# Cross-attention: the layer-0 products of a group in two bursts of three key blocks in place of three bursts of two

## The edit

The products of a layer-0 group stand in two bursts instead of three. Key blocks 3, 4 and 5 of the group before now follow place 2 (key blocks 4 and 5 followed place 1), and key blocks 0, 1 and 2 of this group follow place 7 (they followed places 5 and 8, with key block 3).

```diff
-BURSTS = ({1: [("prev", 4), ("prev", 5)], 5: [("own", 0), ("own", 1)], 8: [("own", 2), ("own", 3)]},
+BURSTS = ({2: [("prev", 3), ("prev", 4), ("prev", 5)], 7: [("own", 0), ("own", 1), ("own", 2)]},
           {1: [("prev", 10), ("prev", 11)], 3: [("prev", 12)], 5: [("own", 0), ("own", 1)], 8: [("own", 2), ("own", 3)],
            11: [("own", 4), ("own", 5)], 14: [("own", 6), ("own", 7)], 16: [("own", 8), ("own", 9)]})
```

## The computation

```python
h = jnp.concatenate([x, latents], axis=1)                       # x: context, latents: the 256 rows
q = (latents @ q_w + q_b).reshape(b, k_len, NH, DH)
kv = (h @ kv_w + kv_b).reshape(b, p + k_len, NH, DH, 2)
kmat, v = (kv[..., 0], kv[..., 1])
attn = jnp.einsum('bkhd,bnhd->bhkn', q, kmat) / DH
attn = jnp.where(full_mask[:, None, None, :], attn, -jnp.inf)
attn = jax.nn.softmax(attn.astype(jnp.float32), axis=-1).astype(q.dtype)
attn_out = jnp.einsum('bhkn,bnhd->bkhd', attn, v).reshape(b, k_len, H)
attn_out = attn_out @ out_w + out_b + residual
```

## Where the time went without the edit

| what | value |
|---|---|
| time, median of 3 runs (lowest to highest) | 1931.68 us (1926.3 to 1935.2) |
| the profiled execution: its time, its span | 1935.8 us, 1934.1 us |
| mean granted TensorE clock | 0.948 |
| TensorE busy, share of the span | 1639.1 us, 85% |
| VectorE busy | 1470.9 us, 76% |
| ScalarE busy | 1251.0 us, 65% |
| GpSimd busy | 244.4 us, 13% |
| TensorE busy from 340 to 440 us, in attention 0 | 94.04 us of 100 |
| VectorE busy there | 69.29 us of 100 |
| ScalarE busy there | 69.76 us of 100 |

### Profiler output for the unedited kernel

The page is one execution under the profiler, slowest core; times in us unless marked ns, Lnnn a source line. Parts: engine busy times, 40 slices in busy tenths (PEclk is TensorE's granted clock), DMA queues, the critical chain, the costliest instruction groups (busy, mean ns, idle before and its releaser), DMA issues. The chain is left out here.

```text
span 1934.1 us, 39480 instructions
## 1 busy us (share of the span) xinstructions
PE 1639.1 (85%) x14756; PEld 745.7 (39%) x14756; DVE 1470.9 (76%) x1966; ACT 1251.0 (65%) x1856; POOL 244.4 (13%) x598
## 2 busy tenths in 40 slices
PE   6998599999857987179999999999999999999975
PEld 5665244444434654023333333333333333333324
DVE  3776567766536653489999999999999999999928
ACT  2333176666716651058888888888888888888870
POOL 2444211111141000100000000000000000000004
PEclk9999599999978998579999999999999999999997
DMA  5998455555342221312222222221222222222103
GB/s 161 273 297 231 98 111 108 111 111 111 76 146 70 101 84 33 95 28 39 40 40 40 40 40 40 39 40 38 40 40 40 39 40 39 40 39 40 30 15 96
DMA packets 231845, 151.89 MB, mean 79 GB/s; under 512 B 159749, under 2 KB 205317, under 8 KB 231638
## 3 DMA queue, kind: packets, MB, share of 16 engines
q1 hardware_dynamic: 225366, 133.21, 29.3%
q0 software_dynamic: 6272, 16.00, 2.7%
HBM read 106.21 MB, written 38.70 MB: 75 GB/s over the span
## 5 line engine op out<-in xcount | busy, mean ns | idle before, releaser
L1291 DVE TENSOR_REDUCE a_m_two<-a_psum 128x1 f32<-128x802 f32 (+1 forms) x1280 | 1172.1, 967 | 180.0 <-PE a_psum L1035 168.0
L1178 ACT ACTIVATE a_probs<-a_psum 128x1024 f32<-128x1024 f32 (+2 forms) x1376 | 1042.4, 806 | 273.4 <-PE a_psum L1072 175.9
L1035 PE MATMUL a_psum<-a_keys,a_queries 48*128 48x401 bf16 (+1 forms) x2560 | 491.6, 341 | 154.1 <-DVE a_m_two L1291 99.0
L1084 PE MATMUL a_psum<-a_probs,a_values 128*32 128x256 f32 (+1 forms) x8192 | 557.2, 387 | 0.1
L1072 PE MATMUL a_psum<-a_queries,a_keys 50*128 50x512 bf16 (+1 forms) x1664 | 406.0, 381 | 25.2 <-ACT a_probs L1178 22.0
L1035 PEld LDWEIGHTS a_psum<-a_keys,a_queries 48*128 48x128 bf16 (+1 forms) x2560 | 137.8, 94 | 514.2 <-DVE a_m_two L1291 262.9
L1084 PEld LDWEIGHTS a_psum<-a_probs,a_values 128*32 128x32 f32 (+1 forms) x8192 | 210.9, 109 | 241.5 <-issue 152.4
L1072 PEld LDWEIGHTS a_psum<-a_queries,a_keys 50*128 50x128 bf16 (+1 forms) x1664 | 112.2, 95 | 127.4 <-ACT a_probs L1178 83.6
L1068 PE MATMUL a_psum<-a_queries,a_keys 99*128 99x256 bf16 x768 | 125.8, 277 | 13.9 <-DMA a_queries<-mrows 7.5
L860 POOL COPY a_values<-a_values_in 128x104 f32<-128x104 f32 (+1 forms) x96 | 33.3, 347 | 817.3 <-PE a_psum L1084 789.5
L253 PE MATMUL proj_psum<-proj_w_v,proj_hT 128*128 128x64 f32 (+2 forms) x480 | 95.7, 344 | 0.0
(11 more groups left out here) (122 smaller groups left out, 915.9 us busy)
## 6 DMA issues: line engine op xcount, KB each, us to landing
a_keys<-kp SPq DMA_DIRECT2D x768, 26.0 KB
proj_hT<-in_ctxT SPq DMA_DIRECT2D x16, 800.5 KB, 9.1
mid_mask<-in_mask SPq DMA_DIRECT2D x16, 800.5 KB, 4.3
kp<-proj_pc_k SPq DMA_DIRECT2D x32, 288.0 KB, 4.6
a_keys<-kp SPq DMA_DIRECT2D x32, 288.0 KB
v<-proj_vals POOLq DMA_DIRECT2D x8, 768.0 KB, 4.9
a_keys<-kp SPq DMA_DIRECT2D x32, 192.0 KB
a_queries<-qp SPq DMA_DIRECT2D x32, 192.0 KB
```

The costliest lines, as they stand in the source:

```text
L1035: mm = nc.tensor.matmul(max_psum[:, k % 2, i, 0:fast.W], queries[slot][r0:r1, j, qb * P:(qb + 1) * P], keys[slot][r0:r1, j % KH, k0:k0 + f ...
L1084: mm = nc.tensor.matmul(out_psum[32 * j:32 * j + 32, :], values[G % 2][0:rows, fast.FIRST // P + kb, j % KH, :], probs_ring[0:rows, 2 * kb ...
L1178: nc.scalar.activation(probs_ring[0:rows, halves[0]:halves[-1] + 1, :], buf[0:rows, 0:len(halves), :], ACT.Exp).then_inc(probs_ready, 1)
L1291: dve.tensor_reduce(m_two[:, G % 2, jq, part:part + 1], max_psum[:, k % 2, :, 0:fast.W], AX.XY, ALU.max).then_inc(first_free, 1)
```

## Measured

Slower: a run takes 0.53% more time than it did.

The changed kernel takes 1941.78 us (median of 6 runs, 1938.31 to 1943.69) beside 1931.24 us before (6 runs, 1926.3 to 1935.2): 10.5 us more, ratio 1.0053 with a 95% interval of 1.0039 to 1.0068. Its profiled execution has a span of 1941.0 us, 6.9 us more than that of the kernel before, of which the profiled execution took 1935.8 us, 4.6 us over its median. From the first fill of attention 0 to its last product it takes 324.6 us (223.54 to 548.13) where the kernel before took 315.4 (227.22 to 542.64; its last products end there, not near 535 us). So the stage lost 9.2 us in these two executions; everything behind it differs by 1.4 us, and the stage began 3.7 us earlier, in code that is the same in both.

A forecast was written before the change was run, and what follows sets the result against it. TensorE's order was taken to set the pace at 9.60 us a group, with two loops close beside it reaching about 10.0 us; about 0.3 us more a group, 9 us over 32, gave 1940 us, range 1922 to 1955.

The forecast's parts named there:

- The sum: Attention 0: period rises by about 0.3 us, 9 us over 32 groups, saved burst included; nothing behind the stage hides it.
- the class of over 0.5% slower: Whole kernel time: the outcome of more than 0.5% slower than the kernel before, given chance 0.42.
- the one within 0.5%: Whole kernel time: the outcome within 0.5% of the kernel before, given chance 0.46.
- What a saved burst is worth: TensorE, attention 0: one burst fewer saves 0.25 us of entry and exit a group, 8 us in 32.
- ScalarE's turns through the two score buffers: Attention 0: four fills in a row pass through two buffers, TensorE waits for ScalarE; about 10.0 us a group.
- the stretch behind the burst after place 7: Attention 0: a three-block burst of about 1.5 us, covered by only one narrow exponential, then four fills in a row.
- The loop of the maxima: Attention 0, maxima stored and read back before the next first fill: 0.5 us longer a group, about 10.0 us.
- a slack of some tenths: Loop of the maxima before the change: 5.72 us from store to next first fill, TensorE waiting 0.32, so tenths at most.

## Afterwards

### Why the prediction was right, and where it was off

**The main cause.** The stage lost time because TensorE, which fills the two score buffers, and ScalarE, which reads them, now wait for each other. Merging the bursts left ScalarE dry behind each of them and took away the burst that used to stand after place 5, while ScalarE reads a wide fill. TensorE then waits 0.59 us before the fill of place 6, 0.29 us before that of place 2 and some 0.18 us before the first fill of a group. The undisturbed group went from 9.60 to 9.97 us, its mean over 29 groups from 9.74 to 10.09 us, which is 10.1 us beside the measured 10.5. With the second burst put back after place 5, still as one burst of three, the 0.59 us went and undisturbed groups took 9.79 to 9.83 us. With the exponentials cut to half their columns the changed order fell by 16.9 us to 1924.9 us and its group to about 9.4 us (the order before, with the same cut, fell by 10.0 us to 1919.59 and to 9.21), while moving the maxima's way through memory to another engine left the group at 9.96 us and the time at 1943.5 us.

**The sum, 9 us more for 1940 us, with no change hidden behind the stage.** Right: 1941.78 us, and what follows the stage took 1.4 us more in the profiled executions. The sum took 0.3 us a group although a loop of 10.0 us stands 0.4 over the 9.60 it started from; 0.37 was measured in undisturbed groups and 0.35 in the mean, so the closeness of the total is in part luck. The ratio of 1.0053 also falls just in the class of over 0.5% slower (chance 0.42) and not in the one within 0.5% (0.46), and its interval, 1.0039 to 1.0068, holds both.

**What a saved burst is worth: estimated 0.25 us a group.** Right in size, but it could not show in the time. By the starts, three bursts of 1.00 us against two of 1.44 save 0.12 us, and one entry less (0.32 us after a fill's start instead of 0.22) saves 0.10. With the exponentials cut short and the maxima sent to memory and back by GpSimd, undisturbed groups took 8.99 us in the changed order and 9.21 in the order before, with about as much waiting in either. The Trainium skill, page "TensorEngine Tiling (Array Packing)", section "Key Properties", states that changing the tiling mode drains TensorE; the trace agrees, as entry and exit of a burst of products with 32 columns a head cost 0.22 us together; that all of it is the drain is not shown.

**ScalarE's turns through the two score buffers come to about 10.0 us.** Right in size, 9.97. Its place was only partly foreseen: the prediction named the stretch behind the burst after place 7, where the trace has 0.18 and 0.29 us before the next group's fills of places 0 and 2; the largest wait, 0.59 us, is ahead of that burst, before place 6.

**The loop of the maxima: 0.5 us longer, and also about 10.0 us.** In this loop the row maxima of a group are turned by TensorE, copied, stored to memory and read back before the next group's first fill. The lengthening was 0.45 us: from the first fill to the store of the turned maxima it took 4.23 us before (492.79 to 497.02) and takes 4.68 us now (458.48 to 463.16). The whole loop is 9.37 us before and 9.82 us now, an estimate from the rows of both kernels. The 5.72 us from the store to the next first fill, from which a slack of some tenths was read, belong to a late group: its read-back was issued 4.08 us after the store, most others near 3.5. But this loop does not set the pace of the changed kernel: with store and read-back moved to GpSimd, and the read-back issued 2.80 us ahead of the first fill in place of 1.80, the group stays at 9.96 us. It lies just behind, and it took over as soon as the score buffers were eased: TensorE waited 13.2 us for it from 240 to 530 us with short exponentials and 10.3 us with the second burst after place 5, against 5.3 in the changed kernel; and with short exponentials the way over GpSimd took undisturbed groups from 9.4 to 8.99 us. The prediction had the second loop as a cause of equal rank; it is the one next in line. The Trainium skill, page "DMA: Bandwidth & Descriptors", section "Anatomy of one DMA — SWDGE (gpsimd) path", states a fixed cost of about 2 us for a transfer, most of it the confirmation that the last byte has landed; with GpSimd issuing, the read-back starts 2.00 us after the store (443.42 to 445.42), which agrees. The loop has two transfers in it; issued by SyncE, the read-back let the first fill start 1.64 us later (491.15 to 492.79).

**What stays open.** Whether any placing of two bursts of three is faster than the three bursts was not settled: the one other placing that was run, the second burst after place 5, took 1951.24 us. That the lower clock in that run followed from the long waits is read from their order in the trace, not shown by an experiment. The order before with the maxima over GpSimd alone was not run, so the share of each loop in the 10.5 us is not measured. Why the read-back comes late in some groups of every kernel is open too.

### What to carry to other kernels

In an interleaved schedule a burst on one engine is also the cover for another engine's long operations. Before merging bursts to save their entries and exits (0.22 us here), write down for each buffer pair what the reader has in hand when the burst starts, and what it must finish before the next write. Count every loop that closes once a period, also those through memory: where two lie within a few per cent, relieving one shows only the other, and an experiment must relieve both before the saved work appears. Then compare undisturbed groups as well as whole times: here 8.99 us against 9.21 stood beside whole times only 3.4 us apart.

### What the runs showed that was not expected

- A wait in the middle of a queue can cost more than the wait that it should cure. With the read-back of the maxima right behind their store on SyncE, ahead of the output stores, SyncE stood 2.9 us a group for the store, and its own list came to more than TensorE's group (10.38 us from one read-back to the next). The changed order took 1954.0 us and the order before 1954.7, 24 and 25 us more than the kernel before beside them, and in the order before the read-back came later than without the edit (5.9 us after the turned maxima on average, 4.8 without).
- A wait of about a microsecond can cost several. In the kernel with the second burst after place 5, TensorE was busy 6.69 of the 8 us up to 473 us, with nearly all of a wait of 1.05 us among them, and its granted clock was 0.50 (1.2 GHz) from 473 to 479 us; that group took 13.55 us instead of 9.8. Two more such stretches had 0.76 and 0.72 (369 to 376 and 506 to 512 us), after waits of 1.13 and 1.39 us, while after three others of 1.02, 1.16 and 1.38 us it stayed at 1.00. The Trainium skill, page "TensorE: Matmul & The Clock Gate", section "What's actually happening", states that the clock has just these two levels, 1.2 and 2.4 GHz, and follows how busy TensorE was; the 0.50 here agrees, and the longer burst (2.79 us against 1.50) shows it at work.
- ScalarE's exponentials cost time even in the order before, where TensorE's matmuls show only 2.2 us of waiting for them: halving their columns brought the group from 9.60 to 9.21 us. The weight loads carry the rest of that wait in the table (24.1 us), so both rows have to be read.
